# Sums over states by accumulating transpositions, and the convolution as four shifted products, in a scan stage

## The diff under test

Four things are changed in the scan stage.

- `add` hands the weighed states to TensorE as the stationary operand of a transposition that accumulates in PSUM; GpSimd writes them in another order of columns for that. The sums then have tokens on partitions. VectorE copies them out (`read_sums`), TensorE transposes them back in two halves (`turn_back`), and VectorE adds the skip term (`add_skip`).
- The x half of the input projection and the convolution become, for each half of the channels, four products over the padded tokens, shifted by one column each. Their weights are the projection's columns times a tap, made once at the start (eight small products and four multiplications). ScalarE pads the tokens (`fill`) and copies the result out (`take_conv`). VectorE's `convolve` is gone.
- The order of the shared bank changes, and parts of a chunk's end move to later slots, layer norm to the next phase; the loop has 26 slots behind the last unit instead of 12.
- Five weights of layer 0 no longer stay in SBUF behind that layer, and the packed taps have another shape.

```diff
-        pad, conv, U = sb("pad", [P, 2, BCH, SEQ + 6]), sb("conv", [P, 2, CH]), sb("u", [P, 2, CH])
+        pad, conv, U = sb("pad", [P, BCH, SEQ + 6]), sb("conv", [P, 2, CH]), sb("u", [P, 2, CH])
...
+            def convolve(q, t):
+
+                d, c = q % 2, q // 2
+                pe.wait_ge(padded, c + 1)
+                take_side(f"conv{t}", q)
+                for j in range(4):
+                    at = 6 - j if d else j
+                    ins = matmul(side, taps[:, 4 * d + j, t * P:(t + 1) * P], pad[:, :, at:at + SEQ], start=j == 0, stop=j == 3)
+                ins.then_inc(put, 1)
...
-                parts = hC[:, u % STR, :].rearrange("p (b t n l) -> p b t n l", b=2, t=2, n=GN)
+                parts = hC[:, u % STR, :].rearrange("p (t n c) -> p t n c", t=2, n=GN)
                 for t in range(2):
                     for n in range(GN):
-                        ins = matmul(k.ps[6 + t][:, p * PAIR:(p + 1) * PAIR], w["ident"], parts[:, :, t, n, :], start=False,
-                                     stop=i >= 2 * SLOTS - GN and n == GN - 1, skip_group_check=True)
+                        ins = matmul(k.ps[6 + p // 2][:, p % 2 * 256 + t * P:p % 2 * 256 + (t + 1) * P], parts[:, t, n, :],
+                                     w["ident"], is_transpose=True, start=False, stop=i >= 2 * SLOTS - GN and n == GN - 1,
+                                     skip_group_check=True)
                 ins.then_inc(added, 1)
+
+            def turn_back(c, t):
+                pe.wait_ge(acc_read, 2 * c + 2)
+                take_side(f"back{t}", c)
+                for p in range(NPAIR):
+                    ins = nc.tensor.transpose(side[:, p * PAIR:(p + 1) * PAIR], yT[:, p, t * P:(t + 1) * P], w["ident"])
+                ins.then_inc(put, 1)
...
+            for i in range(8):
+                ins = matmul(k.ps[i // 2][:, i % 2 * 256:(i % 2 + 1) * 256], w["ident"][0:8, i:i + 1].to_broadcast([8, P]),
+                             w["taps"], start=True, stop=True)
+            ins.then_inc(spread_taps, 1)
+            pe.wait_ge(built, 4)
             for u in range(-SLOTS, END):
...
                 if q < PH:
+                    if s in (0, 1):
+                        convolve(q, s)
                     if s == 3:
                         project(q)
...
                 if ph >= 0 and ph % 2 == 0:
                     if c and s == 4:
+                        turn_back(c - 1, 0)
+                    if c and s == 7:
+                        turn_back(c - 1, 1)
+                    if c and s == 9:
                         out(c - 1)
-                    if c and s == 7:
+                    if c + 1 < NCH and s >= 14:
+                        enter(("z0", "z1")[s - 14], c + 1)
+                if ph >= 2 and ph % 2 == 1:
+                    if s == 4:
                         center(c - 1)
-                    if c and s == 9:
+                    if s == 7:
                         mean(c - 1)
-                    if c + 1 < NCH and s >= 12:
-                        enter(("x0", "x1", "z0", "z1")[s - 12], c + 1)
...
-                four = lambda a: a.rearrange("p (b t c) -> p b t c", b=2, t=2)
-                by = cR[:, g % CR, 2 * p:2 * p + 2].rearrange("p b n l -> p b (n l)").unsqueeze(2).to_broadcast([P, 2, 2, GN * SEQ])
-                nc.gpsimd.tensor_tensor(four(hC[:, u % STR, :]), four(st[:, u % STR, :]), by, ALU.mult).then_inc(read, 1)
...
+                by = cR[:, g % CR, 2 * p:2 * p + 2].unsqueeze(2).to_broadcast([P, 2, 2, GN, SEQ])
+                nc.gpsimd.tensor_tensor(hC[:, u % STR, :].rearrange("p (t n b l) -> p b t n l", t=2, n=GN, b=2),
+                                        st[:, u % STR, :].rearrange("p (b t n l) -> p b t n l", b=2, t=2, n=GN), by,
+                                        ALU.mult).then_inc(read, 1)
...
-            def convolve(q, t):
-                d, c = q % 2, q // 2
-                cw, dst = w[f"convw{d}"], groups(conv[:, t, :])
-                tap = lambda j: pad[:, t, :, 6 - j:6 - j + SEQ] if d else pad[:, t, :, j:j + SEQ]
...
-                link(ts(dst, tap(0), cw[:, t, 0:1], None, ALU.mult))
-                for j in range(1, 4):
-                    ins = stt(dst, tap(j), cw[:, t, j:j + 1], dst, ALU.mult, ALU.add)
...
             def read_sums(c):
                 dve.wait_ge(added, 2 * SLOTS * (c + 1))
+                if c:
+                    dve.wait_ge(put, use["back1", c - 1] + 1)
+                for h in range(2):
+                    nc.vector.tensor_copy(yT[:, 2 * h:2 * h + 2, :].rearrange("p a n -> p (a n)"), k.ps[6 + h]).then_inc(acc_read, 1)
+
+            def add_skip(c, t):
+                dve.wait_ge(put, use[f"back{t}", c] + 1)
                 dve.wait_ge(skipd, 4 * (c + 1))
...
-                for t in range(2):
-                    tt(Y[:, t, :], k.ps[6 + t], SK[:, c % 2, t, :], ALU.add).then_inc(acc_read, 1)
+                tt(Y[:, t, :], side, SK[:, c % 2, t, :], ALU.add).then_inc(got, 1)
```

More of the change, by code:

```diff
@@ L140, in mamba_parts @@
            "eye2": np.tile(np.eye(SEQ, dtype=np.float32), (2, 1))}
+    taps = []
     for d, (s, dp) in enumerate((("", "D"), ("b", "D_b"))):
@@ L148, in mamba_parts @@
         out[f"dtb{d}"] = a[f"L1_attn_dt_proj_b{s}"].reshape(2, P).T
-        out[f"convw{d}"] = tiles(a[f"L1_attn_conv_w{s}"])
+        taps.append(a[f"L1_attn_conv_w{s}"].T)
         out[f"convb{d}"] = a[f"L1_attn_conv_b{s}"].reshape(2, P).T
         out[f"dskip{d}"] = a["L1_attn_" + dp].reshape(2, P).T
+    out["taps"] = np.concatenate(taps)
     return out
@@ L1144, in mamba @@
     NG = UNITS // GN
-    END = UNITS + 12
+    END = UNITS + 26
     STR, CR, DGR = 3, 2, 2
@@ L1149, in mamba @@
         sb = lambda n, s, dt=F32: ctx.enter_context(nc.sbuf_tensor(f"mb_{n}", s, dt))
-        pad, conv, U = sb("pad", [P, 2, BCH, SEQ + 6]), sb("conv", [P, 2, CH]), sb("u", [P, 2, CH])
+        pad, conv, U = sb("pad", [P, BCH, SEQ + 6]), sb("conv", [P, 2, CH]), sb("u", [P, 2, CH])
         ZS, SK, DT = sb("zs", [P, 2, 2, CH]), sb("sk", [P, 2, 2, CH]), sb("dt", [P, 2, 2, CH])
         raw, DU, duT = sb("raw", [P, 2, CH]), sb("du", [P, 2, CH]), sb("dut", [P, 2, NPAIR, 2 * P])
-        zp = raw
+        zp, taps = raw, sb("taps", [P, 8, 256])
         low, mid, BC = sb("low", [104, CH]), sb("mid", [96, CH], BF16), sb("bc", [96, 2, CH], BF16)
@@ L1158, in mamba @@
         cR, dg = sb("cr", [P, CR, BCH, GN, SEQ]), sb("dg", [P, DGR, NPAIR, GN * SEQ])
-        Y, Z, rstd = sb("y", [P, 2, CH]), k.Z, sb("rstd", [P, CH])
+        Y, Z, rstd, yT = sb("y", [P, 2, CH]), k.Z, sb("rstd", [P, CH]), sb("yt", [P, NPAIR, 2 * P])
         cen, sq = Y[:, 0, :], Y[:, 1, :]
-        put, got, cleared, conved, acted, zacted, bounded, softd, ready, splitd, skipd = (k.sem(f"mb_{s}") for s in (
-            "side_put", "side_got", "cleared", "conved", "acted", "zacted", "bounded", "softd", "ready", "splitd", "skipd"))
+        put, got, cleared, spread_taps, built, padded, acted, zacted, bounded, softd, ready, splitd, skipd = (k.sem(f"mb_{s}") for s in (
+            "side_put", "side_got", "cleared", "spread_taps", "built", "padded", "acted", "zacted", "bounded", "softd", "ready", "splitd", "skipd"))
         diag, fed, rep, rep_sb, decayed, ran, read, added = (k.sem(f"mb_{s}") for s in (
@@ L1168, in mamba @@
         block = ctx.enter_context(nc.Block())
-        order = [(n, 0) for n in ("x0", "x1", "z0", "z1")]
-        for ph in range(-1, PH + 1):
+        order = [(n, 0) for n in ("z0", "z1")]
+        for ph in range(-1, PH + 2):
             q, c = ph + 1, ph // 2
+            slots = {}
             if q < PH:
[L1176 to L1190, removed]
+                slots.update({0: ("conv0", q), 1: ("conv1", q), 3: ("xproj", q), 5: ("rate0", q), 6: ("rate1", q), 8: ("bt", q), 10: ("turn0", q), 11: ("turn1", q)})
+            if ph >= 2 and ph % 2 == 0:
+                slots.update({4: ("back0", c - 1), 7: ("back1", c - 1), 9: ("out", c - 1)})
+            if ph >= 2 and ph % 2 == 1:
+                slots.update({4: ("center", c - 1), 7: ("mean", c - 1)})
+            if 0 <= ph < PH and ph % 2 == 0 and c + 1 < NCH:
+                slots.update({14 + i: (n, c + 1) for i, n in enumerate(("z0", "z1"))})
+            order += [slots[s] for s in sorted(slots)]
         use = {name: i for i, name in enumerate(order)}
@@ L1204, in enter @@
                 take_side(name, c)
-                part = ("x0", "x1", "z0", "z1").index(name)
+                part = 2 + int(name[1])
                 matmul(side, w["inT"][:, part * P:(part + 1) * P], tokens[:, cols(c)], start=True, stop=True).then_inc(put, 1)
+            def convolve(q, t):
[6 more added lines that the diff above has]
+                ins.then_inc(put, 1)
             def project(q):
@@ L1292, in _ @@
             pe.wait_ge(cleared, 3)
-            for name in ("x0", "x1", "z0", "z1"):
+            for name in ("z0", "z1"):
                 enter(name, 0)
+            for i in range(8):
```

(66 more changed lines are left out.)

6 lines of the change are left out of this document (removed).

## The program it belongs to

```python
xz = in_proj_w @ tokens                       # 128 -> 512 channels, split in x and z
x = silu(causal_conv(x, conv_w) + conv_b)     # 4 taps for each of 256 channels
x_dbl = x_proj_w @ x                          # 8 rates, 16 B, 16 C
dt = softplus(dt_proj_w @ x_dbl[:8] + dt_proj_b)
# 256 channels, 16 states n, steps l in order:
h[:, n] = exp(dt[l] * A[:, n]) * h[:, n] + dt[l] * x[l] * B[l, n]
y[l]    = sum_n h[:, n] * C[l, n] + D * x[l]
out     = out_proj_w @ sum over both directions of (y * silu(z))
tokens  = layernorm(tokens + out)
```

## The kernel as it stood

| what | value |
|---|---|
| median of 3 runs | 2360.94 us (2359.95 to 2363.2) |
| the profiled execution's own time | 2360.2 us |
| its span in the profile | 2357.9 us |
| TensorE busy, matmul | 1930.2 us (82%) |
| VectorE busy | 1239.1 us (53%) |
| ScalarE busy | 1045.3 us (44%) |
| GpSimd busy | 731.3 us (31%) |
| mean granted clock of TensorE | 0.844 of full speed |

### One profiled run, no edit

The page is one execution under the profiler, slowest core; times in us unless marked ns, Lnnn a source line. Parts: engine busy times, 40 slices in busy tenths (PEclk is TensorE's granted clock), DMA queues, the critical chain, the costliest instruction groups (busy, mean ns, idle before and its releaser), DMA issues. The chain is left out here.

```text
span 2357.9 us, 37109 instructions
## 1 busy us (share of the span) xinstructions
PE 1930.2 (82%) x14922; PEld 1271.7 (54%) x14922; DVE 1239.1 (53%) x1582; ACT 1045.3 (44%) x1819; POOL 731.3 (31%) x464
## 2 busy tenths in 40 slices
PE   2798798698789698889888986898989895877877
PEld 1476466466467376667666752444444451545445
DVE  4643643643543578988989843344243333434434
ACT  5455455555455444455555532345444453222122
POOL 0154055055056165666666840222000000000000
PEclk9699699699699598999999996999898897665676
DMA  5000000000000100000000000000000000000000
GB/s 203 5 1 6 5 1 6 5 1 6 5 1 1 54 1 1 1 1 1 1 1 1 1 29 1 2 2 2 1 2 1 2 2 0 1 5 4 1 4 4
DMA packets 4830, 21.71 MB, mean 9 GB/s; under 512 B 656, under 2 KB 1808, under 8 KB 3216
## 3 DMA queue, kind: packets, MB, share of 16 engines
q1 hardware_dynamic: 4688, 19.63, 2.3%
HBM read 18.58 MB, written 1.05 MB: 8 GB/s over the span
## 5 line engine op out<-in xcount | busy, mean ns | idle before, releaser
L1468 POOL TENSOR_TENSOR mb_hc<-mb_st,mb_cr 128x1024 f32<-128x1024 f32 x128 | 315.2, 2471 | 211.6 <-DVE mb_st L1558 209.5
L1558 DVE TENSOR_TENSOR_SCAN mb_st<-mb_da,psum 128x1024 f32<-128x1024 f32 x128 | 290.3, 2279 | 44.6 <-PE psum L1247 26.7
L1271 PEld LDWEIGHTS psum<-mb_hc,pack_const 128*128 128x128 f32 x2048 | 268.0, 205 | 7.8 <-issue 4.3
L1271 PE MATMUL psum<-mb_hc,pack_const 128*128 128x128 f32 x2048 | 268.6, 288 | 0.0
L1130 POOL TENSOR_TENSOR ffn_hl<-ffn_h,ffn_hh 128x512 fp32r<-128x512 f32 x128 | 164.6, 1288 | 139.9 <-ACT ffn_hh L1034 139.6
L1247 PE MATMUL psum<-mb_dg,mb_dut 64*128 64x256 f32 x1024 | 153.6, 419 | 54.6 <-DVE mb_st L1558 51.0
L913 POOL TENSOR_TENSOR moe_hl<-moe_h,moe_hh 128x512 fp32r<-128x512 f32 x64 | 82.5, 1314 | 337.0 <-ACT moe_hh L902 337.0
L1075 DVE SCALAR_TENSOR_TENSOR ffn_h<-psum,pack_ffn,ffn_s 128x512 f32<-128x512 f32 x128 | 95.7, 751 | 156.0 <-ACT ffn_s L1044 151.2
L1384 ACT ACTIVATE mb_da<-mb_dt,decay 128x512 f32<-128x512 f32 x256 | 169.3, 711 | 0.1
L1247 PEld LDWEIGHTS psum<-mb_dg,mb_dut 64*128 64x128 f32 x1024 | 95.5, 196 | 104.8 <-issue 81.5
L1330 ACT ACTIVATE mb_cr<-psum 128x512 f32<-128x512 f32 x128 | 75.7, 592 | 147.9 <-PE psum L1256 147.5
(11 more groups left out here) (371 smaller groups left out, 4107.9 us busy)
## 6 DMA issues: line engine op xcount, KB each, us to landing
landed<-pack_experts_dram SPq DMA_DIRECT2D x8, 1024.0 KB, 8.2
pack_cross<-pack_cross_dram SPq DMA_DIRECT2D x1, 3086.0 KB, 10.0
pack_setup<-pack_setup_dram SPq DMA_DIRECT2D x1, 1313.0 KB, 6.7
Xin<-xT_dram SPq DMA_DIRECT2D x5, 256.0 KB, 3.0
pack_last<-pack_last_dram SPq DMA_DIRECT2D x1, 1088.5 KB, 6.1
out_dram<-tokens SPq DMA_DIRECT2D x4, 256.0 KB, 2.2
pack_mamba<-pack_mamba_dram SPq DMA_DIRECT2D x1, 894.0 KB, 8.8
pack_const<-pack_const_dram SPq DMA_DIRECT2D x1, 631.5 KB, 3.9
```

Source lines behind the costliest of these rows:

```text
L1271: ins = matmul(k.ps[6 + t][:, p * PAIR:(p + 1) * PAIR], w["ident"], parts[:, :, t, n, :], start=False, stop=i >= 2 * SLOTS - GN and n == G ...
L1468: nc.gpsimd.tensor_tensor(four(hC[:, u % STR, :]), four(st[:, u % STR, :]), by, ALU.mult).then_inc(read, 1)
L1558: nc.vector.tensor_tensor_scan(st[:, u % STR, :][:, way], a[:, way], x[:, way], 0.0, ALU.mult, ALU.add).then_inc(ran, 1)
```

## Measured

Change in run time: +0.83%.

The changed kernel took 2382.65 us (median of 5 runs, 2376.43 to 2386.63), the kernel before 2360.69 us in the same comparison: a ratio of 1.0083, with a 95% interval of 1.0062 to 1.0103. It is slower by 0.8%, where 2.6% faster was forecast. The profiled execution of the changed kernel took 2380.67 us with a span of 2378.6 us, 20.7 us longer than the 2357.9 us of before.

A forecast was written before the change was run, and what follows sets the result against it. TensorE was taken to pace quiet slots, VectorE those with preparation. Savings of 60 us over seven phases and 7 us in the last, against about 8 us added, made 59 us less: 2300 us, range 2265 to 2330.

The forecast's parts named there:

- the first two slots, about 17 us now, would become TensorE's 13 us: First two scan slots of a phase: VectorE loses 11 us of convolution, TensorE gains 8.2 us of products.
- Halved adding: Adding the states on TensorE in each scan unit: eight transpositions replace sixteen instructions, about 1.0 us instead of 1.95.
- 0.4 us less per quiet slot: Slots without interfering preparation: from TensorE's 3.17 us to GpSimd's about 2.75; 4 us in a phase with ten.
- 7 us in the last phase: Last of the eight scan phases, which has no preparation of a next phase: 7 us less.
- About 8 us: Added cost: spreading taps and a slow-clock convolution at the stage's start; one more copy, transposition and addition in the tail.
- The rival that the forecast named: Convolution products delay TensorE's feeds every phase and idle drops its clock below 0.93 to 1.00: near 2385 us; slower 0.08.

## Looking back

### Why the prediction was wrong

**The main cause.** The change moved work off VectorE that the scan was waiting for, and put TensorE's share of it into places where the scan waits just as well. Among the scans VectorE worked 76 us less and stood idle 59.5 us more, so that 16.5 us were left. The forecast had 67 us: 32 for the first slots of the phases and 35 for quicker adding. With the transpositions alone, the convolution left on VectorE, 6.5 us came among the scans, and moving the convolution brought another 10.0 us. Against these stand 21.1 us at the stage's start and tail, which is a loss of 4.6 us for the stage itself, and 15.9 us in the stage behind it, whose code is the same. Both losses, in the stage and behind it, were shown by runs. With the same products moved into two slots in which VectorE has other work for 6 to 7 us, and the silu two slots earlier, the scans took 496.1 us instead of 562.9, and the kernel 2326.45 us. TensorE's granted clock among the scans was 0.95 there instead of 0.89, with the same work it was busy 42.1 us less, and that run does not tell how much of the 66.8 us the clock gave. And the kernel before, given nothing but 6.1 us of idle behind its scan stage, took 586.0 instead of 568.5 us for the next stage and 2384.31 us in all, about as long as the changed one.

**The step that failed first: "the first two slots, about 17 us now, would become TensorE's 13 us".** The forecast compared the two engines' sums of work for these slots, in which a phase's convolution stands. They fell even further, from 15.9 to 9.2 us (mean distances between starts of scans), but slots 2 and 3 rose from 11.1 to 15.3 us. The convolution is the head of a chain: copy, silu, projection, and a copy on VectorE that stands in order ahead of the next scan. The chain sets those slots, on whichever engine its first link is done. With the convolution's products four slots earlier and the silu two, VectorE's wait for the projection fell from 71.3 to 39.7 us and slots 0 to 4 from 31.8 to 25.1 us. But the scans waited 70.3 instead of 49.3 us for their inputs, since TensorE, at 2.26 us a unit, had no slack in the new place either: the three slots there (12 to 14) rose from 7.5 to 13.0 us. With one product instead of four in that place, the scans took 522.1 instead of 552.7 us. So the chain and the products' own time are each a part of the cause. How the 59.5 us divide between them in the changed kernel was not measured apart.

**Halved adding, "0.4 us less per quiet slot" and 7 us in the last phase, failed as much.** A quiet slot is one in which nothing of the next phase holds the unit up. The instruction count and the 1.0 us for a unit's adding were right (1.04 us at full clock). The size was not: instead of 35 us, transpositions alone, with the convolution left on VectorE, won 6.5 us among the scans, 2.8 of them in the last phase. The forecast took one interval of 3.17 us between feeds for the quiet slot; such slots had averaged 2.79 us, and became 2.69 us with the transpositions alone and 2.99 us in the changed kernel. A row of the trace before bounds the term: in the whole stage VectorE's scans waited only 26.7 us for TensorE's feeds, so quicker feeds alone could hardly win more. With the transpositions alone that wait was 20.6 us.

**"About 8 us" for the stage's start and tail** was mis-sized: it was 13.8 and 7.3 us. At the start, spreading the taps took 7.2 us, their multiplication 2.5 us more, and the first convolution 6.5 and 3.7 us, all in sequence, and the second half of the convolution alone at full clock. In the tail the detour of the sums (a copy, two transpositions, two additions) is 3.9 us, from 1.2 us between the reading of the sums and the gating to 5.1; and the three products behind it ran at half clock (3.78, 2.04 and 2.05 us instead of 1.98, 1.10 and 1.10), another 3.7 us. From the last scan to the next stage the granted clock was 0.59 instead of 0.98.

**What the forecast did not speak of** is the next stage. It was taken to be the same, and its instructions are. Its time, though, depends on how much of it TensorE spends at its lower clock: the granted clock was 0.88 before and 0.86 after, and TensorE was busy 16.8 us longer with the same instructions. With 6.1 us of idle ahead of it the kernel before took 17.5 us longer for this stage, at 0.85. The Trainium skill, on the page "TensorE: Matmul & The Clock Gate", under "What's actually happening", says that the chip's watch over TensorE's activity is free-running and does not start anew with a kernel. The paused kernel is in keeping with that, but no run here shows the watch itself. The unprofiled runs show totals only, so how long this stage was in each of them is not known.

**The rival that the forecast named**, at 2385 us with a chance of 0.08 for a slower kernel, came closest: the convolution's products delay feeds, and the granted clock falls, from 0.92 to 0.89 among the scans. That its number was met within 3 us is in part luck. The scans as a whole became 16.5 us faster, and the loss came from the stage's start and tail and from the next stage, which the rival did not add up. Its weight on the clock among the scans was too high. With transpositions alone the clock there was 0.82, the lowest of all, and the scans were still 6.5 us faster than before.

### What to carry to other kernels

Before work is moved from one engine to another, look at which wait its result ends. The first link of a chain that an in-order engine waits on gained little here by a change of engine alone. It gained much when it was also started earlier, in slots where the receiving engine was itself waiting; slots in which two engines take 2.26 and 2.28 us have room for neither's work. And where an untouched stage can shift by 16 us with what comes ahead of it, judge a change of 20 us by the stage it acts on, and test an unchanged stage's difference with a pause.

### What was not expected of the hardware

One stage with the same instructions took 568.5 to 587.2 us in eight profiles, at granted clocks of 0.88 to 0.85, and 6.1 us of idle ahead of it was enough to go from one end almost to the other. The time of its start in the program does not decide it: three kernels that came to it at 1402.8 to 1403.0 us took 574.7, 568.5 and 578.0 us for it.

Three of the convolution's operations on VectorE, each with two inputs in SBUF, took 2.33 us with GpSimd idle, at the stage's start, and 4.30 and 5.80 us beside GpSimd's work. The trace before shows it:

```profile
770.65 2.33 DVE L1492 SCALAR_TENSOR_TENSOR mb_conv<-mb_pad,pack_mamba,mb_conv 128x512 f32<-128x512 f32 x3
...
1113.04 4.30 DVE L1492 SCALAR_TENSOR_TENSOR mb_conv<-mb_pad,pack_mamba,mb_conv 128x512 f32<-128x512 f32 x3
...
1119.95 5.80 DVE L1492 SCALAR_TENSOR_TENSOR mb_conv<-mb_pad,pack_mamba,mb_conv 128x512 f32<-128x512 f32 x3
```

The Trainium skill, on the page "SBUF — State Buffer", under "Who interferes with whom", says that a VectorE instruction with two inputs in SBUF contends with a GpSimd instruction that reads SBUF. The times agree with it. GpSimd gained nothing when these operations went, 2451 against 2471 ns for a weighing.
